# Transformer layer: heads split over two halves of the partitions, six double score steps per batch

**Profiler page.** How to read it: one execution, slowest core, us unless ns; L and a number is a source line. 1 busy time by engine, 2 the same in 40 slices (tenths; PEclk the granted TensorE clock), 3 DMA queues, 4 the chain that set the end, 5 groups by cost and what they waited for, 6 DMA issues and landing times.

```text
span 774.7 us, 13371 instructions
## 1 busy us (share of the span) xinstructions
PE 613.9 (79%) x4348; PEld 492.3 (64%) x4408; DVE 402.6 (52%) x982; ACT 310.1 (40%) x631; POOL 306.0 (39%) x493
## 2 busy tenths in 40 slices
PE   3249695997979988796969696969696979889772
PEld 2136464776757867685857585857575767767662
DVE  2333432563544666474747373747565665636432
ACT  3103131352533545362635353535354454535532
POOL 3511121241432536262525353443435363525533
PEclk9999999995875999898989898989999898989976
DMA  6314122041130415142322323141415040410000
GB/s 236 65 30 69 42 43 56 15 83 29 33 79 15 90 33 90 33 72 50 57 66 43 80 34 75 38 84 31 92 24 99 19 89 18 84 28 16 14 14 27
DMA packets 39539, 42.52 MB, mean 55 GB/s; under 512 B 2896, under 2 KB 36816, under 8 KB 39504
## 3 DMA queue, kind: packets, MB, share of 16 engines
q1 hardware_dynamic: 39504, 42.07, 26.5%
HBM read 12.44 MB, written 4.19 MB: 21 GB/s over the span
## 4 chain that ended last, share of the span: by engine, by line
PE 40%; SPq 22%; DMA 21%; issue 6%; DVE 5%; ACT 3%; POOL 3%; ACTq 0%; POOLq 0%; DVEq 0%
DMA k_stack<-kn_l 21%; SPq L357 12%; PE g_bank L264 11%; PE s_bank L454 8%; SPq L349 7%; PE t_bank L479 5%; PE y_bank L494 4%; PE f_bank L264 4%; SPq L362 2%; PE g_bank L385 2%; PE g_bank L463 2%; PE y_bank L497 2%; PE s_bank L451 2%; DVE latT_l L786 1%; SPq L327 1%
## 5 line engine op out<-in xcount | busy, mean ns | idle before, releaser
L1026 POOL TENSOR_SCALAR_AFFINE_SELECT probs<-probs 128x256 f32<-128x256 f32 (+1 forms) x192 | 93.4, 486 | 338.8 <-ACT probs L678 338.7
L678 ACT ACTIVATE probs<-t_bank 128x512 f32<-128x512 f32 x192 | 114.7, 597 | 250.4 <-PE t_bank L479 250.3
L794 DVE TENSOR_REDUCE mx<-s_bank 128x2 f32<-128x512 f32 (+1 forms) x192 | 131.4, 685 | 132.0 <-PE s_bank L454 131.2
L454 PE MATMUL s_bank<-k_stack,q_stack 48*128 48x128 f32 (+1 forms) x512 | 124.4, 350 | 82.4 <-DMA k_stack<-kn_l 73.3
L454 PEld LDWEIGHTS s_bank<-k_stack,q_stack 48*128 48x128 f32 x512 | 85.7, 223 | 42.6 <-issue 31.8
L479 PE MATMUL t_bank<-q_stack,k_stack 49*128 49x128 f32 (+1 forms) x512 | 104.1, 310 | 0.0
L1033 POOL TENSOR_TENSOR h_l<-gu,h_h 128x256 fp32r<-128x256 f32 x96 | 70.4, 733 | 55.7 <-ACT h_h L650 55.2
L479 PEld LDWEIGHTS t_bank<-q_stack,k_stack 49*128 49x128 f32 x512 | 87.2, 223 | 0.5 <-issue 0.2
L451 PEld LDWEIGHTS s_bank<-mask_s 128*128 128x128 bf16 x192 | 20.0, 104 | 104.4 <-DMA k_stack<-kn_l 68.5
L264 PE MATMUL f_bank<-wdn_h,h_h 128*128 128x256 f32 x192 | 63.1, 346 | 5.3 <-POOL h_l L1033 5.3
L697 ACT ACTIVATE th<-g_bank,half_gs 128x256 f32<-128x256 f32 x83 | 39.4, 474 | 61.5 <-PE g_bank L264 59.7
(11 more groups left out here) (146 smaller groups left out, 1252.2 us busy)
## 6 DMA issues: line engine op xcount, KB each, us to landing
q_stack<-q_h SPq DMA_DIRECT2D x64, 128.0 KB
xT_raw<-in_xT SPq DMA_DIRECT2D x16, 256.0 KB, 9.6
k_stack<-latT_h SPq DMA_DIRECT2D x32, 128.0 KB
q_stack<-q_l SPq DMA_DIRECT2D x32, 128.0 KB
k_stack<-kn_h SPq DMA_DIRECT2D x32, 128.0 KB
xb<-in_x SPq DMA_DIRECT2D x16, 256.0 KB, 2.6
out<-x SPq DMA_DIRECT2D x16, 256.0 KB, 6.6
k_stack<-latT_l SPq DMA_DIRECT2D x16, 128.0 KB
```

Of the source, the lines that this page charges most:

```text
L454: mm = pe.matmul(o[:, n * w:(n + 1) * w], qs[0:TERMS, h, q0:q0 + P], ks[0:TERMS, h, 0:w], start=False, stop=True, skip_group_check=True)
L678: nc.scalar.activation(flat(o), t_bank[i % 2][:, :], ACT.Exp, scale=DH ** -0.5).then_inc(p_exp[i], 1)
L794: dve.tensor_reduce(o, view, AX.X, ALU.max).then_inc(s_max[i], 1)
L1026: pool.affine_select(out=v, in_=v, compare_op=ALU.is_ge, fill=0.0, base=0, pattern=[[0, PER if small else 2], [1, P]], channel_multiplier= ...
```

**Starting point.**

| what | value |
|---|---|
| time, median of 3 runs | 768.3 us (767.78 to 770.01) |
| span of the profiled execution | 774.7 us |
| TensorE matmul busy | 613.9 us (79%) |
| VectorE, ScalarE, GpSimd busy | 402.6, 310.1, 306.0 us |
| chain that ended last | PE 40%, SPq 22%, DMA 21%, issue 6%, DVE 5% |
| costliest item of that chain | DMA k_stack<-kn_l, 21% |
| waits of score matmuls (L454) for DMA k_stack<-kn_l | 73.3 us in 13 waits |

**Reference program.**

```python
# attention, x: (16, 256, 256), float32
c_q = layernorm(x @ W_d_q.T + b_d_q) * g + b                  # 85 wide
q = (c_q @ W_u_q.T + b_u_q) -> heads; q = [q_n, rotary(q_r)]  # 8 + 8
c_kv = x @ W_d_kv.T + b_d_kv                                  # 128 + 8
k_n, v = split(layernorm(c_kv[:128]) @ W_u_kv.T + b_u_kv)     # 8 + 16 per head
k = [k_n, rotary(c_kv[128:]) for every head alike]
y = softmax(causal(q @ k.T / 4)) @ v
x = layernorm(x + y @ W_o.T + b_o)
# feed-forward
h = silu((x @ gate_w.T) * gate_s) * ((x @ up_w.T) * up_s)     # 704 wide
out = layernorm(x + (h @ down_w.T) * down_s)
```

**Change tried.** The 16 heads are split over two halves of the partitions: even heads lie on partitions 0 to 48, odd heads on 64 to 112, so that a stack is 113 of 128 partitions by 8 heads. A step treats twice as many heads, with one matmul of each half in turn, into the two banks of one tile; there are six steps per batch. The tile of two banks is the only one for the scores, and likewise for the transposed scores: each step waits for the reading of the step before. The maxima, exponentials and causal masks are single instructions over both banks. The stacks take 18 DMAs (six of latents and six of keys with 8 rows by 8 heads, six of queries with 16 rows by 8 heads), the maxima two. The other work is put on the six steps in a new order on each engine; the output projection stands behind the scores of step 0, and gate/up tile 4 ahead of them.

```diff
-STEPS = 3 * QUADS
+OCTS, HALVES, HALF = 2, 2, H // 2
+BASE = P // HALVES
+STEPS = 3 * OCTS
-GATE_UP_STEP = {4: 0, 6: 1, 7: 2, 9: 3, 11: 4, 1: 5}
-DOWN_STEP = {8: 0, 9: 1, 11: 2, 0: 3, 2: 4, 4: 5}
+GATE_UP_STEP = {2: 0, 3: 1, 4: 2, 5: 3, 0: 4, 1: 5}
+DOWN_STEP = {3: 0, 4: 1, 5: 2, 0: 3, 1: 4, 2: 5}
...
-        q_stack = [sb(f"q_stack{i}", [TERMS + 1, H, T], F32R) for i in range(2)]
+        q_stack = [sb(f"q_stack{i}", [P, HALF, T], F32R) for i in range(2)]
...
-        s_bank = [bank(f"s_bank{i}") for i in range(2)]
-        t_bank = [bank(f"t_bank{i}") for i in range(2)]
+        s_bank = ctx.enter_context(nc.psum_tensor("s_bank", [P, HALVES, 512], F32))
+        t_bank = ctx.enter_context(nc.psum_tensor("t_bank", [P, HALVES, 512], F32))
...
+        def group(i):
+            o, n = divmod(i, 3)
+            return (PER * o, PER, True) if n == 0 else (PER * o + 2 * n - 2, 2, False)
...
 # SyncE, one slot
-                if C:
-                    m_row(t - 2, par, 3)
...
                 if B:
                     m_row(t - 1, 1 - par, 0)
...
                     sp.wait_ge(latT_lo, n_a)
                     for row, part in ((8, latT_h), (24, latT_h), (40, latT_l)):
-                        sp.dma_start(ks[row:row + DR, :, :].bitcast(F32),
-                                     part[KR0:KR0 + DR, 0:1, :].bitcast(F32).broadcast_to([DR, H, T])).then_inc(stack_in, 16)
-                if B:
-                    m_row(t - 1, 1 - par, 1)
-                if A:
+                        for a in range(HALVES):
+                            sp.dma_start(ks[BASE * a + row:BASE * a + row + DR, :, :].bitcast(F32),
+                                         part[KR0:KR0 + DR, 0:1, :].bitcast(F32).broadcast_to([DR, HALF, T])).then_inc(stack_in, 16)
                     sp.wait_ge(q_lo, n_a)
                     for row, part in ((0, q_h), (16, q_l), (32, q_h)):
-                        for n in range(2):
-                            sp.dma_start(qs[row + n * DN:row + (n + 1) * DN, :, :].bitcast(F32),
-                                         part[:, n, :].bitcast(F32)).then_inc(stack_in, 16)
+                        for a in range(HALVES):
+                            sp.dma_start(qs[BASE * a + row:BASE * a + row + DH, :, :].bitcast(F32),
+                                         part[:, a, :].bitcast(F32)).then_inc(stack_in, 16)
                     sp.wait_ge(kn_lo, n_a)
                     for row, part in ((0, kn_h), (16, kn_h), (32, kn_l)):
-                        sp.dma_start(ks[row:row + DN, :, :].bitcast(F32), part[:, :].bitcast(F32)).then_inc(stack_in, 16)
-                if B:
-                    m_row(t - 1, 1 - par, 2)
+                        for a in range(HALVES):
+                            sp.dma_start(ks[BASE * a + row:BASE * a + row + DN, :, :].bitcast(F32),
+                                         part[a:P:HALVES, :].bitcast(F32)).then_inc(stack_in, 16)
...
+                if B:
+                    m_row(t - 1, 1 - par, 1)
...
 # TensorE, scores
-                if i >= 2:
-                    pe.wait_ge(s_max[i - 2], b + 1)
+                if i:
+                    pe.wait_ge(s_max[i - 1], b + 1)
...
-                for n, h in enumerate(heads):
-                    mm = pe.matmul(o[:, n * w:(n + 1) * w], qs[0:TERMS, h, q0:q0 + P], ks[0:TERMS, h, 0:w],
-                                   start=False, stop=True, skip_group_check=True)
+                for j in range(n):
+                    for a in range(HALVES):
+                        rows = slice(BASE * a, BASE * a + TERMS)
+                        mm = pe.matmul(s_bank[:, a, j * w:(j + 1) * w], qs[rows, j0 + j, q0:q0 + P],
+                                       ks[rows, j0 + j, 0:w], start=False, stop=True, skip_group_check=True)
...
 # TensorE, transposed scores
-                if i >= 2:
-                    pe.wait_ge(p_exp[i - 2], b + 1)
+                if i:
+                    pe.wait_ge(p_exp[i - 1], b + 1)
...
-                for n, h in enumerate(heads):
-                    mm = pe.matmul(o[:, n * w:(n + 1) * w], ks[:, h, k0:k0 + P], qs[:, h, T - w:T],
-                                   start=True, stop=True)
-                mm.then_inc(t_pe[i % 2], 1)
+                for j in range(n):
+                    for a in range(HALVES):
+                        rows = slice(BASE * a, BASE * a + TERMS + 1)
+                        mm = pe.matmul(t_bank[:, a, j * w:(j + 1) * w], ks[rows, j0 + j, k0:k0 + P],
+                                       qs[rows, j0 + j, T - w:T], start=True, stop=True)
+                mm.then_inc(t_pe[i], 1)
...
 # TensorE, order of one slot after the change
                 for i in range(STEPS):
+                    if up_tile:
+                        gate_up(t, up_tile[1], par, up_tile[0], exact)
+                    if B:
+                        scores(b, 1 - par, i)
                     if i == 0 and F:
                         out_proj(t, f, par)
+                    if i == 3 and A:
                         queries(t, par)
+                        keys(t, par)
                     if i < LAG:
                         if C:
                             scores_t(c, par, i + LAG)
                     elif B:
                         scores_t(b, 1 - par, i - LAG)
+                    if i == 0:
+                        if A:
+                            down(t, par)
+                        if C:
+                            pv(c, par, 1)
+                    if i == 1 and F:
+                        x1_transpose(t, f, par)
+                    if i == 2:
+                        if C:
+                            pv(c, par, 2)
+                        if A:
+                            lat_transpose(t, par)
+                        if B:
+                            max_transpose(t, b, par, 0)
...
```

More of the change, by code:

```diff
@@ L241, in gate_up_bank @@
         def gate_up_bank(t, par, j):
-            return s_bank[j % 2] if isinstance(t, int) and t > BATCH else shared(par, f"gu{j}")
+            return s_bank[:, j % 2, :] if isinstance(t, int) and t > BATCH else shared(par, f"gu{j}")
         def shared_free(pe, t, name):
@@ L428, in values @@
                 mm.then_inc(v_pe, 1)
[L430 to L434, removed]
             def scores(b, par, i):
-                heads, small = group(i)
+                j0, n, small = group(i)
                 if i == 0:
-                    pe.wait_ge(stack_in, 16 * 12 * (b + 1))
+                    pe.wait_ge(stack_in, 16 * STACK_DMAS * (b + 1))
@@ L486, in pv @@
[L486 removed]
+                if q == 0:
+                    pe.wait_ge(v_out, b + 1)
+                pe.wait_ge(p_mask[3 * (q // 2) + 1 + q % 2], b + 1)
                 if q % 2 == 0:
@@ L607, in slot @@
-                    if i == 6 and A:
-                        queries(t, par)
-                    if i == 8:
-                        if down_tile:
-                            ff_down(down_tile[1], down_tile[0], exact)
-                        if A:
-                            values(t, par)
-                    if i == 9 and C:
-                        to_tokens(t, c, par, 0)
-                    if B:
-                        scores(b, 1 - par, i)
+                        queries(t, par)
+                        keys(t, par)
@@ L622, in slot @@
                         scores_t(b, 1 - par, i - LAG)
-                    if i == 9 and C:
-                        to_tokens(t, c, par, 1)
-                    if down_tile and i != 8:
+                    if i == 0:
[3 more added lines that the diff above has]
+                            pv(c, par, 1)
+                    if in_slot(t, 0) and i == 1:
+                        bias_products()
+                    if i == 1 and F:
[4 more added lines that the diff above has]
+                        if A:
+                            if in_slot(t, 0):
+                                pe.wait_ge(const_out, 1)
+                            lat_transpose(t, par)
+                        if B:
+                            max_transpose(t, b, par, 0)
+                    if i == 3 and C:
+                        pv(c, par, 3)
+                    if i == 4:
+                        if A:
+                            values(t, par)
+                        if C:
+                            to_tokens(t, c, par, 0)
+                            to_tokens(t, c, par, 1)
+                    if i == 5:
+                        if B:
+                            pv(b, 1 - par, 0)
+                        if C:
+                            y_transpose(t, c, par)
+                        if B:
+                            max_transpose(t, b, par, 1)
+                    if down_tile:
                         ff_down(down_tile[1], down_tile[0], exact)
-                    if up_tile and i in AFTER_SCORES:
-                        gate_up(t, up_tile[1], par, up_tile[0], exact)
-                    if i == 10 and C:
-                        y_transpose(t, c, par)
             first_slots(slot)
```

(113 more changed lines are left out.)

254 lines of the change are left out of this document (89 added, 165 removed).

**Effect.** Change in run time: +1.9%.

The changed kernel takes 782.33 us (median of 4 runs, 779.1 to 792.88) against 769.15 us (767.78 to 777.36): 1.9% slower, ratio 1.0189 with a 95% interval of 1.0112 to 1.0265. Some executions of either kernel are in a slower state: medians here are of all executions, ratios and their intervals of the others alone.

The account below looks back on a forecast made before the run. The loop through the score stacks, 40.83 us per period, was taken as the bound. Legs of about 19.5 and 20.7 us sum to 40.2 us, 0.6 us less, times about 17 periods: -10 us, so 757 us, range 705 to 808.

Parts of the forecast that it names:

- What bounds the kernel: One batch's trip through the score stacks sets the period, 40.83 us; TensorE is busy only 34.43 us of it.
- The work leg: From the first score matmul to the next stack DMA issue: 16.85 us was to become about 19.5 us.
- about +3 us: Between first scores and latents: output projection's twelve matmuls at the low clock and layer norm now precede gate/up tile 0.
- The row of negated maxima ahead of the latent rows: At the issue of the stack DMAs: issuing this row first was to add 0.9 us.
- The DMA leg: Issuing and moving the stacks, up to the first score matmul: 23.98 us was to become about 20.7 us.
- query DMAs with sixteen destination rows: In stack filling: sixteen engines instead of eight move the queries' 768 KB at twice the rate, saving about 3.9 us.
- The six more DMAs: In stack filling: about 0.65 us each to issue, mostly overlapping, counted as +0.6 us.
- The side-by-side score matmuls: At most halving 1024 score matmuls: about 2.6 us of TensorE per batch, half between first scores and latents, -1.3 us.
- 17 periods: Over the whole kernel: the 0.6 us saved per period, times about 17 periods, gives -10 us.
- The other side: DMAs don't spread over more engines, longer leg stays, slot 43 us, about 805 us; slower by over 0.3% had chance 0.37.

**Why the prediction was wrong.**

It forecast 757 us, a gain of 10 us, with 0.55 for faster; the kernel took 782.33 us and became 1.9% slower. The cause is the place of the first layer norm in the loop. In steady state a period goes from the first DMA of a batch's stacks to their landing (DMA leg) and from there over scores 0 to 2 to the next latents (work leg). The change put the output projection behind the wait for the stacks, and the normalising behind gate/up tile 5 and the maxima of step 1. In the trip traced the work leg went from 17.5 to 22.5 us, and the shorter DMA leg gave back only 3.1 us; over twelve periods the averages are 18.6 to 24.2 us and 23.3 to 20.3 us. With the output projection and the normalising put back ahead, and every wide step, double bank and DMA of the change kept, the kernel took 719.48 us, 6.5% less than before. With the late order alone in the old kernel it took 816.52 us beside 779.4 us.

- **What bounds the kernel.** Right: the loop over the stacks sets the period, not the busy time of TensorE, which fell from 613.9 to 574.2 us while the kernel became slower.
- **The work leg, forecast to grow from 16.85 to 19.5 us.** The sign and the place were right: the output projection and the layer norm in front of gate/up tile 0 were named. The term of "about +3 us" for them is the step that failed. The projection's matmuls alone took 2.86 us. Behind them TensorE waited 3.03 us for the normalised rows and 0.62 us for their transposed low part, and behind the pause the clock was 0.50 for 5.6 us with 4.98 us of work in them, about 2.5 us more than at 1.00. The sum had the matmuls and left out the pause and the second fall of the clock. From the landing of the stacks on, the leg grew by 5.0 us in that trip and by 5.6 us on average, not by 2.65. The four parts make 9.0 us; other work in the leg became shorter, among it the score matmuls below, and no run prices each part. With the late order alone in the old kernel the leg was 20.8 us, with the projection at the low clock and without the pause; with the early order in the changed kernel it was 19.2 us.
- **The row of negated maxima ahead of the latent rows, forecast at +0.9 us.** Its issue took 0.58 us (446.04 to 446.62), mostly while the latents' low part was still being made (until 446.49). The first DMA of the latent rows starts 0.32 us behind the end of that part, in place of 0.09 us before, so the row cost about 0.2 us.
- **The DMA leg, forecast to fall from 24.0 to 20.7 us.** It fell from 23.3 to 20.2 us (24.0 counts 0.67 us more, up to the first score matmul). That is the forecast size for a wrong reason, and so luck. The reason given was that query DMAs with sixteen destination rows use sixteen engines and run at twice the rate. With that alone in the old kernel the DMA share rose to nine tenths, but at 106 to 119 GB/s, and the last DMA took 11.35 us to land, not less than the 10.6 us of before. The 210 GB/s taken as proof of the higher rate stand just behind the issue of a 256 KB load of input. The Trainium skill (page "DMA: Bandwidth & Descriptors", section "Why a DMA increments its semaphore by 16 and not by 1") says that the number of engines is the largest up to 16 that divides the slowest dimension of both sides; the rise of the share from five to nine tenths agrees, and shows that this isn't yet a rate. The six more DMAs, forecast at +0.6 us, cost nothing that shows (23.1 us with all eighteen in the old kernel, against 23.3 us). What helped was the upper half of the partitions: with all eighteen DMAs kept to partitions 0 to 47 the leg was 23.1 us, with half of them on 64 and up 20.2 us, in kernels that differ in the order of other work too. The Trainium skill's page "SBUF — State Buffer", section "Door 1: The DMA port swizzle", has partitions 0 to 63 reach only 8 of 16 ports, and 64 to 127 the others; these two runs agree.
- **The side-by-side score matmuls, forecast at -1.3 us in the leg and 2.6 us per batch.** At full clock four of them with 256 columns, two on each half, take 0.34 us to the start of the next group (453.19 to 453.53), where two took 0.34 us before (409.29 to 409.63); eight with 128 columns take 0.59 us (448.12 to 448.71), where four took 0.50 us (421.15 to 421.65). The Trainium skill (page "TensorEngine Tiling (Array Packing)", section "Theoretical Speedup") gives up to twice the speed for contractions of at most 64 rows; the 256-column groups agree, the 128-column groups come to 1.7 times. An estimate from these four times, taken for the transposed scores too, is 4.4 us per batch at full clock, so this gain was larger than forecast. It lies under the larger terms.
- **Single banks.** Waits of score matmuls for the maxima are 2.9 us in the whole trace after, so waiting for the only two banks cost TensorE next to nothing. That doesn't clear the wide steps of all cost: with the early order the leg was on average 19.2 us, still 1.8 us more than in most trips of the old kernel.
- **The ends of the kernel.** The prediction multiplied by 17 periods. The start behaves otherwise: without feed-forward work the period was 33.9 against 38.2 us, and the fourth stack landed 22.0 us earlier, part of it because a stop of TensorE of 6 to 7 us no longer stood in the chain but fell into a wait for the stacks. Twelve steady periods cost 31.1 us more and the end 7.2 us more. Without that start the loss would have been over 4% (an estimate, 38.3 of 774.7 us).
- **The other side, forecast at 805 us if the DMAs don't spread over more engines.** It named the wrong leg: the DMA leg shrank and the kernel became slower all the same. Its sum is also a little short: the prediction's own 19.5 and 23.98 us make 43.5 us in place of 43, and about 813 us.

**What to carry to other kernels.**

Where a wait for DMA sets the period of a software pipeline, work of an engine that fits into the wait cost nothing here, and work moved behind it cost its full time, at the low clock. Before a change reorders engines, list for each engine what stands between the end of that wait and the next issue, with the chains that other engines close in between. Read more than one trip of the loop: here the trips of one trace differ by 4 to 9 us with the same work. The matmuls behind a new pause of TensorE have to be priced too: here they ran at half the clock.

**What the runs showed of the hardware.**

- In the changed kernel a pause of 3.03 us of TensorE was followed by a granted clock of 0.50 over the next 5.6 us; the wait of 3.17 us for the stacks was followed by 0.55 over 6.1 us. With the transposition of the normalised rows and gate/up tile 0 moved behind the latents, TensorE waited 1.77 us for the stacks and the clock behind that was 1.00 over 14.1 us.
- The low clock can last much longer with TensorE busy: in the old kernel it was 0.50 over 25.4 us (225.7 to 251.1) with TensorE busy for 24.5 us. Two of twelve periods were of this kind there, and took 47.6 us in place of 40.8. With the same matmuls and query DMAs of sixteen rows, five of twelve were, and took 48.4 to 49.6 us in place of 41.4 to 42.0.
- More busy DMA engines were not more bytes: in the old kernel five slices at five tenths moved 65 to 103 GB/s, and with query DMAs of sixteen rows four slices at nine tenths moved 106 to 119 GB/s into the same 48 partitions.
- Two matmuls of 48 rows on different halves of the partitions took the time of one: 0.34 us for four of 256 columns, against 0.34 us for two on one half. With all matmuls of one half ahead of those of the other it was 0.34 us again (453.16 to 453.50).
- Issuing a DMA from SyncE took 0.60 to 0.64 us with 64 KB or 128 KB alike when nothing held it back, so six more DMAs lengthened the issue by 1.8 us (12.7 us before, 425.28 - 412.59, and 14.5 us with eighteen DMAs into partitions 0 to 47, 453.78 - 439.25), and the drain behind it shrank by as much.
